# Graph attention over a dense adjacency: the last node loads moved, the tail reordered, the last store awaited elsewhere

**Profile.** One profiled execution on the slowest core, in us unless ns is written; L12 is line 12 of the kernel. 1 busy time (PEld: TensorE's weight loads), 2 busy tenths in 40 slices (PEclk: granted clock), 3 DMA queues, 4 the chain that ended last, 5 costly groups with the idle time before them and its releaser, 6 DMA issues.

```text
span 157.2 us, 3289 instructions; the slowest of 8 cores (155.7 to 157.2 us)
## 1 busy us (share of the span) xinstructions
PE 138.7 (88%) x1183; PEld 117.8 (75%) x1183; DVE 114.3 (73%) x401; ACT 112.7 (72%) x175; POOL 28.4 (18%) x58
## 2 busy tenths in 40 slices
PE   6988838969999987999999978999999999999930
PEld 6877626848888865888887856888888888887810
DVE  0289495199739497989899999374998994457780
ACT  3135659299998955998949488899888999633430
POOL 3400300310070000080000310130004300055270
PEclk9999995999999999999999999999999999999995
DMA  4999999999999999999999999999999991000325
GB/s 112 218 323 304 357 342 311 360 360 336 309 337 347 345 353 342 338 323 345 303 317 306 310 330 342 365 325 330 347 342 346 331 352 77 4 0 0 136 65 77
DMA packets 7650, 43.49 MB, mean 277 GB/s; under 512 B 848, under 2 KB 1104, under 8 KB 3536
## 3 DMA queue, kind: packets, MB, share of 16 engines
q1 hardware_dynamic: 7632, 43.26, 83.4%
HBM read 42.21 MB, written 1.05 MB: 275 GB/s over the span
## 4 chain that ended last, share of the span: by engine, by line
DMA 43%; PE 37%; ACT 9%; DVE 4%; POOL 2%; issue 2%; SPq 0%; ACTq 0%
DMA raw<-in_adjT 39%; PE banks L776 32%; ACT mask L439 6%; DMA x_all<-in_x_nodes 4%; PE banks L246 3%; ACT G L420 2%; POOL rstd L276 1%; PE banks L231 1%; DVE junk_dve L501 1%; DVE mask L632 1%; ACT banks L430 1%; PE banks L762 1%; POOL var L274 1%; DVE Zf L618 1%; PE banks L769 0%
## 5 line engine op out<-in xcount | busy, mean ns | idle before, releaser
L776 PE MATMUL banks<-G,mask 128*128 128x257 f16 x1024 | 119.3, 275 | 9.6 <-ACT mask L439 8.6
L776 PEld LDWEIGHTS banks<-G,mask 128*128 128x128 f16 x1024 | 99.0, 98 | 27.8 <-issue 10.0
L439 ACT ACTIVATE mask<-raw,step_bias 128x1024 f16<-128x1024 int32 x62 | 67.4, 1140 | 15.0 <-DMA raw<-in_adjT 15.0
L387 POOL TENSOR_TENSOR e<-euler,above 128x4 f32<-128x4 f32 (+1 forms) x15 | 17.5, 1179 | 99.8 <-DVE above L526 99.8
L420 ACT ACTIVATE G<-x_all,e 128x256 f16<-128x256 f32 x64 | 27.1, 496 | 4.1 <-POOL e L387 4.0
L541 DVE SCALAR_TENSOR_TENSOR G<-x_all,e,G 128x256 f16<-128x256 f32 x64 | 26.7, 481 | 4.5 <-ACT G L420 4.4
L501 DVE CUSTOM_DVE_ANT_0 junk_dve<-x_all,wd 128x256 bf16<-128x256 f32 x60 | 21.6, 421 | 0.3 <-DMA x_all<-in_x_nodes 0.3
L549 DVE TENSOR_SCALAR banks<-banks,e 128x257 f32<-128x257 f32 x28 | 11.7, 485 | 9.5 <-PE banks L776 6.7
L568 DVE TENSOR_TENSOR xsum<-xsum,x_all 128x1024 f32<-128x1024 f32 x14 | 17.1, 1220 | 0.0
L430 ACT ACTIVATE banks<-banks,e 128x257 f32<-128x257 f32 x28 | 10.7, 439 | 1.8 <-PE banks L776 1.8
L246 PE MATMUL banks<-consts,ZT 128*128 128x256 f32 x32 | 8.2, 382 | 0.0
(11 more groups left out here) (72 smaller groups left out, 66.3 us busy)
## 6 DMA issues: line engine op xcount, KB each, us to landing
raw<-in_adjT SPq DMA_DIRECT2D x32, 1024.0 KB, 16.3
x_all<-in_x_nodes SPq DMA_DIRECT2D x16, 512.0 KB, 17.2
out<-y SPq DMA_DIRECT2D x1, 512.0 KB, 3.0
consts<-in_W_att SPq DMA_DIRECT2D x1, 259.5 KB, 3.1
out<-y SPq DMA_DIRECT2D x1, 256.0 KB, 4.0
out<-y SPq DMA_DIRECT2D x2, 128.0 KB, 3.3
```

What stands on the lines that cost most here:

```text
L387: nc.gpsimd.tensor_tensor(e[:, cols], euler[:, 0:JT + with_factor], above[:, cols], ALU.pow).then_inc(e_set, 1)
L439: nc.scalar.activation(mask[:, n % MSK, at], raw[:, n % RAW, at], ACT.Sigmoid, bias=step_bias[:, 0:1], scale=200.0).then_inc(mask_set, 1)
L776: return nc.tensor.matmul(bank(h * IT + i)[:, 0:E1], mask[:, n % MSK, at:at + P], g_slot(b)[:, t, part, 0:E1], start=(b == 0 and t == 0 an ...
```

**Old kernel.**

- time, median of 3 runs (lowest to highest): 159.45 us (158.89 to 159.46)
- the profiled execution: time, span of the slowest core: 159.0 us, 157.2 us
- spans of the 8 cores: 155.7 to 157.2 us
- busy share of the span: TensorE, VectorE, ScalarE, GpSimd: 88%, 73%, 72%, 18%
- TensorE busy in 80 to 100, 100 to 120, 120 to 134, 134 to 144 us: 17.96, 19.84, 14.00, 10.00 us
- DMA rate in the same four stretches: 324, 340, 259, 0 GB/s
- granted TensorE clock, mean of the slowest core: 0.976

**Computes.**

```python
def layer(X, A, W_fc, b_fc, w_att, b_att):          # X 8192x256, A 8192x8192 int32
    H = X @ W_fc + b_fc
    s_src, s_dst = H @ w_att[:256], H @ w_att[256:]
    scores = s_src[:, None] + s_dst[None, :] + b_att
    scores = where(A > 0, scores, -1e9)
    return softmax(scores, axis=1) @ H

def reference(x, adj, ...):
    return layernorm(x + layer(x, adj, ...), axis=-1)   # eps = 1e-5
```

**Modification.** LOAD_AT gives the chunk ahead of which a block of nodes is loaded: blocks 12 to 15 go from chunks 19, 20, 25, 26 to 21, 22, 26, 27. Their scores, the spreads of the last two maxima, the additions to the sum of nodes, its folding and its total move back by up to one chunk; the last spread is issued inside a chunk's products. For the last segment ScalarE scales and copies the first tile after the mask of chunk 30 and ahead of that of chunk 31. The four reciprocals of a half become one instruction. The constant of the layer norm's variance enters as a third group of the statistics that are aggregated, and GpSimd's addition goes. In the last chunk transpositions and projections come one tile later. SyncE's wait for the four stores stands behind the block's closing barrier, and its hint location behind the loads.

```diff
 SECOND_OPENED = {AT[(SEG_START[s], 1)]: s for s in range(1, SEGS)}
+LAST_OPENED = AT[(SEG_START[SEGS - 1], 1)]
 PARTS = 2
...
-SOURCE_SLOT, BIAS_SLOT, FOLD_SLOT, TOTAL_SLOT, GUARD_SLOT = 6, 12, 26, 28, 29
-ADD_AT = (None,) + tuple(min(q + 8, 20) for q in range(1, 11)) + (20, 22, 23, 26, 26)
-CONSTANTS = 12
+SOURCE_SLOT, BIAS_SLOT, FOLD_SLOT, TOTAL_SLOT, GUARD_SLOT = 6, 12, 27, 29, 29
+ADD_AT = (None,) + tuple(min(q + 8, 20) for q in range(1, 11)) + (20, 22, 23, 26, 27)
+CONSTANTS = 14
 EPS = 1e-5
+EPS_STATS = 6
+STATS = EPS_STATS + 3
 NEG_INF = -1.0e9
...
-SCORE_AT = (None, 0, 2, 2, 4, 4, 5, 9, 10, 11, 16, 17, 19, 20, 24, 25)
-LOAD_AT = SCORE_AT[:NB - 2] + (25, 26)
-SPREAD_AT = (None, 1, 3, 6, 12, 18, 21, 26)
-SPREAD_BANK = (0, 0, 1, 4, 5, 6, 3, 7)
-SPREADS = {n: s for s, n in enumerate(SPREAD_AT) if s}
+SCORE_AT = (None, 0, 2, 2, 4, 4, 5, 9, 10, 11, 16, 17, 20, 21, 25, 26)
+LOAD_AT = SCORE_AT[:NB - 4] + (21, 22, 26, 27)
+SPREAD_AT = (None, (1, 0), (3, 0), (6, 0), (12, 0), (18, 0), (22, 0), (26, 3))
+SPREAD_BANK = (0, 0, 1, 4, 5, 6, 4, 7)
+ZEROED = 3
+SPREADS = {n: s for s, (n, t) in enumerate(SPREAD_AT[1:], 1)}
...
         rden = sb("rden", [P, RT])
-        stats = sb("stats", [P, RT, 6])
+        stats = sb("stats", [P, RT, STATS])
         mv = sb("mv", [P, RT, 2])
-        var = sb("var", [P, RT])
         rstd = sb("rstd", [P, RT])
...
         rescaled = [sem("rescaled0"), sem("rescaled1")]
+        side_zeroed = sem("side_zeroed")
         xsum_set, fold_set, prior_mm, prior_set = sem("xsum_set"), sem("fold_set"), sem("prior_mm"), sem("prior_set")
...
                 self.y_set, self.stats_set, self.mv_set = sem(path + "_y_set"), sem(path + "_stats_set"), sem(path + "_mv_set")
-                self.var_set, self.rstd_set, self.shift_set = sem(path + "_var_set"), sem(path + "_rstd_set"), sem(path + "_shift_set")
+                self.rstd_set, self.shift_set = sem(path + "_rstd_set"), sem(path + "_shift_set")
                 self.out_dve, self.out_act = sem(path + "_out_dve"), sem(path + "_out_act")
...
-        def reciprocal(dve, f, r):
-            dve.wait_ge(f.zf_set, r + 1)
-            nc.vector.reciprocal(rden[:, r:r + 1], Zf[:, r % IT, D:E1]).then_inc(f.rden_set, 1)
+        def reciprocals(dve, f, h):
+            dve.wait_ge(f.zf_set, (h + 1) * IT)
+            nc.vector.reciprocal(rden[:, h * IT:(h + 1) * IT], Zf[:, :, D]).then_inc(f.rden_set, 1)
...
             dve.wait_ge(f.y_mm, r + 1)
-            dve.wait_ge(f.rden_set, r + 1)
+            dve.wait_ge(f.rden_set, r // IT + 1)
             nc.vector.scalar_tensor_tensor(out=y[:, r, :], in0=y_bank(r), scalar=rden[:, r:r + 1],
...
             dve.wait_ge(f.y_set, r + 1)
-            nc.vector.bn_stats(stats[:, r, :], y[:, r, :]).then_inc(f.stats_set, 1)
+            nc.vector.bn_stats(stats[:, r, 0:EPS_STATS], y[:, r, :]).then_inc(f.stats_set, 1)
...
             pool.wait_ge(f.mv_set, r + 1)
-            nc.gpsimd.tensor_scalar(var[:, r:r + 1], mv[:, r, 1:2], EPS, None, ALU.add).then_inc(f.var_set, 1)
-            pool.wait_ge(f.var_set, r + 1)
-            nc.gpsimd.tensor_tensor(rstd[:, r:r + 1], var[:, r:r + 1], mhalf[:, :], ALU.pow).then_inc(f.rstd_set, 1)
+            nc.gpsimd.tensor_tensor(rstd[:, r:r + 1], mv[:, r, 1:2], mhalf[:, :], ALU.pow).then_inc(f.rstd_set, 1)
...
-        block = ctx.enter_context(nc.Block())
+        body = ExitStack()
+        block = body.enter_context(nc.Block())
...
         def _(sp):
-            ahead = sp.mark_branch_hint_location()
...
                     sp.dma_start(raw[:, n % RAW, :], adjT[b, h]).then_inc(raw_in[n % RAW], 16)
+            ahead = sp.mark_branch_hint_location()
             store(sp, fast, 0, IT, stored)
...
             again = sp.value_load(flag[0:1, 0:1], min_val=0, max_val=1)
-            sp.wait_ge(stored, 16 * 4)
             with general_path(sp, ahead, "general_sp", again):
...
             nc.gpsimd.memset(prior[:, D:E1], N * TINY).then_inc(const_set, 1)
+            nc.gpsimd.memset(stats[:, :, EPS_STATS:STATS - 1], 0.0).then_inc(const_set, 1)
+            nc.gpsimd.memset(stats[:, :, STATS - 1:STATS], EPS * D).then_inc(const_set, 1)
             for column, bound in ((G_MAX, SCORE_MAX), (G_MIN, SCORE_MAX), (G_SRC, SCORE_MAX),
...
                     to_mask(n)
-                if n + 1 in SECOND_OPENED:
+                if n + 1 in SECOND_OPENED and n + 1 != LAST_OPENED:
                     rescale_high(SECOND_OPENED[n + 1])
+                if n == LAST_OPENED:
+                    rescale_high(SEGS - 1)
+                    transposed(act, fast, 0)
                 if n + 1 in OPENED:
                     high(OPENED[n + 1])
-            for r in range(IT):
+            for r in range(1, IT):
                 transposed(act, fast, r)
...
                 dve.wait_ge(top_set, s + 1)
+                if s == ZEROED:
+                    nc.vector.memset(side(SPREAD_BANK[s]), 0.0).then_inc(side_zeroed, 1)
                 if s == 0:
...
                     dve.wait_ge(fast.zt_mm, r - IT + 1)
-                    dve.wait_ge(fast.rden_set, r - IT + 1)
+                    dve.wait_ge(fast.rden_set, 1)
                 nc.vector.tensor_tensor(Zf[:, r % IT, 0:E1], prior[:, :], bank(r)[:, 0:E1], ALU.add).then_inc(fast.zf_set, 1)
...
             for n, (b, h) in enumerate(CHUNKS):
-                if n in SPREADS:
+                at_start = n in SPREADS and SPREAD_AT[SPREADS[n]][1] == 0
+                if at_start:
                     finish_top(SPREADS[n])
...
                     low(after)
+                if n in SPREADS and not at_start:
+                    finish_top(SPREADS[n])
                 if 0 <= n - SOURCE_SLOT < RT:
...
                 sums(r)
-                reciprocal(dve, fast, r)
+            reciprocals(dve, fast, 0)
             dve.wait_ge(xb_set, RT)
...
                 end_of(dve, fast, r)
-            for r in range(IT, RT - 1):
+            for r in range(IT, RT):
                 sums(r)
-                reciprocal(dve, fast, r)
-            residual(dve, fast, IT)
-            sums(RT - 1)
-            reciprocal(dve, fast, RT - 1)
-            moments(dve, fast, IT)
-            deviation(dve, fast, IT)
-            end_of(dve, fast, IT + 1)
+            reciprocals(dve, fast, 1)
+            for r in range(IT, RT - 2):
+                end_of(dve, fast, r)
             end_of(dve, fast, RT - 2)
...
                         dve.wait_ge(slow.zt_mm, IT)
-                        dve.wait_ge(slow.rden_set, IT)
+                        dve.wait_ge(slow.rden_set, 1)
                     for t in range(IT):
...
                         nc.vector.tensor_copy(Zf[:, r % IT, D:E1], bank(IT + r % IT)[:, 0:1]).then_inc(slow.zf_set, 1)
-                        reciprocal(dve, slow, r)
+                    reciprocals(dve, slow, h)
                     for r in range(h * IT, (h + 1) * IT):
...
                 opens, last_block = b == SEG_START[s], b == NB - 1
+                if n in SPREADS and SPREAD_AT[SPREADS[n]][1] == 0:
+                    broadcast_top(SPREADS[n])
+                if n == TOTAL_SLOT:
+                    total_nodes()
                 if n == 1:
...
                     pe.wait_ge(top_set, SPREADS[n - 1] + 1)
+                    if SPREADS[n - 1] == ZEROED:
+                        pe.wait_ge(side_zeroed, 1)
                 if n == AT[(NB - LAST_BLOCKS, HALVES - 1)]:
...
                 for t, i in pairs:
+                    if t and i == 0 and n in SPREADS and SPREAD_AT[SPREADS[n]][1] == t:
+                        broadcast_top(SPREADS[n])
                     if h == 0 and (i == 0 or last_block):
...
-                if i >= 1:
-                    transpose_sums(pe, fast, IT + i - 1)
                 if i >= 2:
-                    project(pe, fast, IT + i - 2)
+                    transpose_sums(pe, fast, IT + i - 2)
+                if i >= 3:
+                    project(pe, fast, IT + i - 3)
...
             for n in range(1, NCH):
-                if n in SPREADS:
-                    broadcast_top(SPREADS[n])
-                if n == TOTAL_SLOT:
-                    total_nodes()
                 products(n)
-            transpose_sums(pe, fast, RT - 1)
             for r in range(RT - 2, RT):
-                project(pe, fast, r)
+                transpose_sums(pe, fast, r)
+                project(pe, fast, r - 1)
+            project(pe, fast, RT - 1)
             pe.wait_ge(held_set, 1)
...
+        body.close()
+        nc.sync.wait_ge(stored, 16 * 4)
```

**Estimate beforehand.** Transfers were taken to bound the kernel up to about 100 us, then TensorE, then a short chain of VectorE, GpSimd and the last store. Gains of 1.0, 0.3, 0.4 and 0.6, together 2.3 us, gave 157.2 us, range 155.9 to 158.8.

**Outcome.** The edit saved 1.1% of the run time.

The new kernel takes 157.15 us (median of six runs, 156.90 to 157.44); the kernel before, measured beside it, 158.89 us (158.04 to 159.46). The ratio is 0.9891, with a 95% interval of 0.9858 to 0.9925: 1.7 us faster. The spans of the eight cores are 153.2 to 155.5 us where they were 155.7 to 157.2.

A forecast was written before the change was run, and what follows sets the result against it.

The forecast's parts named there:

- The sum of 2.3 us: Whole kernel: forecast gain from the moved loads 1.0, TensorE and VectorE 0.3, GpSimd 0.4 and the store wait 0.6 us.
- moving node loads back: Blocks 12 and 13 behind two adjacency chunks: both mask waits, 1.8 us, go; only about 1.0 us of it kept.
- TensorE's two waits: Up to about 100 us: TensorE idle 1.12 and 0.71 us for masks of two late adjacency chunks; both would go.
- The way to a slower kernel: Last blocks: VectorE becomes the limit, late maximum included; TensorE loses 3.9 us, about 161.1 us; expected a few tenths; slower 0.05.
- The tail: End of kernel: later transpositions take row-sum stops out of the path, 0.3 us; GpSimd loses the constant's addition, 0.4 us.
- GpSimd term: Last tiles: the constant's addition, 0.23 us, and about 0.07 between instructions leave GpSimd's chain, twice, counted as 0.4 us.
- 0.3 us on TensorE and VectorE: Last four tiles: one transposition more of slack removes TensorE's row-sum stops; VectorE works back to back, 0.3 us.
- The barrier: Kernel's end: the 1.9 us wait for the last store runs beside the closing barrier, saving an estimated 0.6 us.

**Why the prediction was right, and which term was wrong.**

The main cause of the gain is the end of the kernel: SyncE's wait for the last store now runs beside the barrier that closes the program's block, and the chain of the last tiles is shorter. The moved loads bring nothing measurable. With only the wait moved behind the barrier the kernel took 160.02 us beside 161.10 (ratio 0.9936, interval 0.9913 to 0.9960); with only the tail's changes 160.18 beside the same 161.10 (0.9951, 0.9917 to 0.9984); with only the new schedule of loads, and ScalarE's new order in the last segment, 160.11 beside 159.74 (1.0016, 0.9990 to 1.0043). The first two add up to 1.1%, and the whole change measured 1.1% (0.9891). The parts of the tail were run together only, so what each is worth is read from the traces.

**The time of 157.2 us was right, and partly by luck.** The sum of 2.3 us was taken off a median of 159.45 us. The kernel before measured 158.89 us in more runs, and the change gave 1.7 us. The surplus in the forecast gain, 0.6 us, and the surplus in the starting time, 0.56 us, cancelled.

**The step that failed: moving node loads back would be worth about 1.0 us.** The adjacency comes in 32 chunks, 0 to 31, and the nodes in 16 blocks, all through one queue. The prediction saw rightly that TensorE's two waits at chunks 19 and 20 (1.12 and 0.71 us on core 0) would go. It checked only the chunk behind block 13 for what would follow, and not the chunks that stand behind all of the node loads. From 86 to 120 us the queue was busy nearly without a break, at 340 GB/s before and 335 after, and moving loads within it did not make it end sooner. Two rows of ScalarE's masks of chunk 27, the kernel before and then the new one, core 4 of both:

```profile
119.91 2.19 ACT L439 ACTIVATE mask<-raw,step_bias 128x1024 f16<-128x1024 int32 x2 [0.82 <-DMA raw<-in_adjT]
```

```profile
119.77 2.19 ACT L444 ACTIVATE mask<-raw,step_bias 128x1024 f16<-128x1024 int32 x2 [2.12 <-DMA raw<-in_adjT]
```

This chunk has all 16 blocks ahead of it in either order, and its mask begins at the same time: at 119.56 us before and 119.47 after, means of the eight cores, on each of them upon its landing. ScalarE is only ready for it sooner and waits 2.12 us where it waited 0.82. With the whole new order TensorE's waits between 88 and 134 us came to 2.20 us, mean of the cores, where they were 1.93. With blocks 12 and 13 moved and 14 and 15 left, they turned up at chunks 25 and 26 instead and came to 1.51 us; that kernel took 158.59 us, where the one with all four blocks put back took 158.91, which is within the interval.

**The way to a slower kernel was named, and part of it came true.** The prediction priced VectorE's work between the low halves of blocks 14 and 15 and a late last maximum at 3.9 us at most. It expected at most a few tenths of that, and its sum took nothing off for it. The addition and the folding cost nothing: they run behind block 14's low halves, and block 15's chunk starts without a wait for its own. The maximum did: its spread is issued three steps of eight products, 3 x 0.93 us, later in the order of TensorE's work, and behind it stands a fixed chain: the maximum at 119.87 us, the power on GpSimd from 120.64 to 122.65, four scalings on VectorE to 124.35, the low halves from 124.54. Chunk 28 waited 1.24 us for this on core 4, and 0.7 to 1.8 us on all eight. Together with chunk 27's wait of 0.34 us this gave back 1.58 of the 2.13 us that core 4 had waited at chunks 19 and 20 before. With the spread one step earlier that wait fell from 1.30 to 0.52 us, mean of the cores, but the time stayed (0.9900 beside the whole change's 0.9891): other waits, for block 15's scores and chunk 27's mask, took part of its place. All of TensorE's waits between 88 and 134 us came to 1.51 us there, where the whole change has 2.20; a gain of that size would lie within the interval.

**The tail was right, and its GpSimd term too small.** Forecast were 0.3 us on TensorE and VectorE and 0.4 us on GpSimd. On core 4, from the row sum of tile 4, the first of the last four tiles, to the end of the last aggregate it took 7.40 us before and 7.13 after, 0.27 less; from there to the flag 1.64 before and 1.05 after, 0.59 less. The prediction counted the addition and the gap behind it, 0.23 and 0.07 us, for two tiles: that is 0.6 us and not the 0.4 that it put into its sum, and 0.6 is what came. The reason is that GpSimd fell behind VectorE before: with the addition on top of the power and the shift it took 1.33 us per tile, where VectorE took 1.07. The chain of the kernel before and then of the new one at that place, core 4 of both, from the view that follows the work that ended last:

```profile
150.81 0.57 POOL rstd L276
151.38 0.22 POOL var L274
151.60 0.07 issue
151.67 0.59 POOL rstd L276
```

```profile
150.53 0.44 DVE stats L267
150.97 0.02 issue
150.99 0.21 DVE mv L271
151.20 0.07 issue
151.26 0.62 POOL rstd L280
```

Before, the last power followed GpSimd's own work for the tile ahead; after, it follows VectorE's aggregate, and GpSimd is no longer what limits. The aggregate with nine numbers in place of six costs 0.20 us in place of 0.18.

**The barrier was mis-sized: 0.6 us forecast, 1.0 to 1.1 measured alone.** In the kernel before, SyncE waited 1.9 us for the stores ahead of the closing barrier, and the prediction guessed that letting the two run side by side would save 0.6 us. After the change the span's end follows the flag by 2.52 us, mean of the cores, where it was 3.69; about 0.3 us of this fall is the two last stores' own, which landed in 2.7 us in place of 3.0, means of the cores. Two of the eight cores show no wait for the stores at all, and those two end 1.9 to 2.0 us after the flag, which bounds the closing barrier; on the other six the wait is 0.2 to 1.4 us. So the store is hidden behind the barrier on two cores, and on six the barrier behind the store. The prediction took a guess at the overlap from one wait; the time from the flag to the end of the span, 3.8 us on the slowest core, was the better row. The two stores of 128 KB landed 2.0 to 3.4 us after their issue (each core's median, both kernels), though at 340 GB/s the data of one would take an estimated 0.4 us. The Trainium skill, "DMA: Bandwidth & Descriptors", section "Anatomy of one DMA — SWDGE (gpsimd) path", puts the fixed cost of a transfer at about 2 us whatever its size, and most of that down to the receipt from the target memory. It tells this of the queue that GpSimd issues and not of SyncE's; the trace agrees in so far as the landing time is mostly not data, and differs in that stores of one size took from 2.0 to 3.4 us.

**What stays open.** The two chains put together, with the old schedule of loads, measured 0.9857 (0.9820 to 0.9894) and the whole change 0.9891 (0.9858 to 0.9925); the kernel before took 161.10 us beside the one and 158.89 beside the other. Whether the new schedule costs 0.3% in the whole or nothing is not settled by these. Nor is the move of SyncE's hint location, which was in no run by itself, and whether moving blocks 12 and 13 alone keeps a few tenths of a microsecond.

**What to carry to other kernels.**

Where transfers run at their full rate, look at the last piece that the engine needs and ask whether it lands sooner: an order that removes early waits without making that piece land sooner had most or all of them come back later here. If a load is put off, follow everything computed from it (here a maximum, a power, four scalings) to the place where it is first needed. At the end of a program, a completion that nothing on the chip reads can be awaited behind the closing barrier; here that alone was worth 1.0 to 1.1 us of 161.1.

**What was not expected of the hardware.**

In both kernels that had the old schedule with the new tail, VectorE stands still for 0.25 us between two instructions of the last tiles on all eight cores, with nothing that the trace shows to wait for; in the whole change, in the kernel with blocks 14 and 15 put back and in the one with the earlier spread it does not. The row, from core 2 of the kernel with the schedule put back:

```profile
152.57 0.48 DVE L262 SCALAR_TENSOR_TENSOR y<-banks,rden,xb 128x256 f32<-128x256 f32 x1 [0.25 <-issue]
```

The instructions of the tail are the same in all of these; the two that stop lack one small VectorE instruction much earlier, so the same code lies at another place in the stream. That the fetching of instructions is behind it is a guess, and was not tried. The instruction starts 0.45 us after the one ahead of it, and 0.11 us where there is no stop. These 0.34 us are most of what lengthens the way from tile 4's sum to the flag from 8.2 to 8.6 us.
